# Second mask matmul moved to POOL as a selection, rows sent by eight heads, spare banks in the first and last row, narrow bias products

### What is the reference?

```python
x = L0_attn_x                                            # (8, 256, 128)
x = _layernorm(x + _L0_attn_ref(x, ...), axis=-1)        # 16 heads of 8, softmax over all keys
x = _layernorm(x + _L0_ffn_ref(x, ...), axis=-1)         # top 2 of 8 experts, silu
x = _layernorm(x + _L1_attn_ref(x, ...), axis=-1)        # 16 heads of 64, rotary, causal, one latent of 64
x = _layernorm(x + _L1_ffn_ref(x, ...), axis=-1)         # row g: (x W1[g]^T + b1[g]) W2[g]^T + b2[g]
```

```python
scores = jnp.einsum('bhsd,bhtd->bhst', q, k) / jnp.sqrt(jnp.float32(D))
causal = jnp.triu(jnp.full((S, S), -jnp.inf, dtype=jnp.float32), k=1)
probs = jax.nn.softmax((scores + causal[None, None]).astype(jnp.float32), axis=-1)
```

### What does the change do?

Five things change together; the strings in ORDER are new for every engine.

1. The matmul that adds the mask in the second pass of the second attention is gone. After the exponential, POOL sets the weights of future keys to zero in the two 128x128 blocks on the diagonal (affine_select, 128x256 elements for each head, 128 of them), and the product with the latent rows waits for POOL (past3) where it waited for ScalarE.
2. Keys and queries of the second attention go through DRAM by eight heads: the first eight are put and fetched without a wait for the other eight, and one put takes the place of two.
3. In the first and the last row, every second expert and every second projection uses a spare bank (PC in row 0, PA in row 7) in place of PB.
4. The bias products are made 32 partitions wide, four side by side, in one bank, copied by ScalarE, written to DRAM and read back broadcast to 128 partitions.
5. The weights are loaded in the order x, w1, proj, ffn, att3, w2 (w2 and att3 stood before ffn).

```diff
-                for n in ("x", "w1", "proj", "w2", "att3", "ffn"):
+                for n in ("x", "w1", "proj", "ffn", "att3", "w2"):
...
-        w_banks = [PB[:, 0], PB[:, 1], PC[:, 0], PC[:, 1], PCo[:], PC[:, 0], PC[:, 1], PCo[:]]
+        w_banks = [PB[:, 0], PB[:, 1], PC[:, 1], PCo[:], PC[:, 1], PCo[:], PC[:, 1]]
+        spare = {0: PC, B - 1: PA}
+        def up_bank(b, e):
+            return (spare[b] if b in spare and e % 2 else PB)[:, 0]
+        def proj_banks(b, n):
+            return spare[b] if b in spare and n % 2 else PB
+        def before(b, n):
+            return n - 1 if b in spare else n
...
# SyncE
+                for j in range(4):
+                    sp.dma_start(bc_rows[:, j:j + 1].rearrange("a j d -> j a d"),
+                                 bc_parts[32 * j:32 * j + 1].rearrange("p (a d) -> p a d", a=2)).then_inc(bc_put, 16)
+                yield
+                sp.wait_ge(bc_put, 16 * 4)
+                sp.dma_start(bc[:].rearrange("p b d -> p (b d)"),
+                             bc_rows.rearrange("a j d -> (a j d)").unsqueeze(0).to_broadcast([P, B * D])).then_inc(bc_moved, 16)
...
-                            for e in range(2):
-                                sp.dma_start(rows_[e, :, :, :, ch, :].rearrange("h p j n -> (p j) h n"), hl[:, e, ch]).then_inc(put, 16)
+                            sp.dma_start(rows_[ch].rearrange("e h p j n -> (p j) (e h) n"), hl[:, ch].rearrange("p e h n -> p (e h) n")).then_inc(put[ch], 16)
...
-                        sp.wait_ge(k_heads_put, 16 * upto(b, 4))
+                        sp.wait_ge(k_heads_put[ch], 16 * upto(b, 1))
...
-                        sp.wait_ge(q_heads_put, 16 * upto(b, 4))
+                        yield
+                        sp.wait_ge(q_heads_put[ch], 16 * upto(b, 1))
...
# POOL, chain3
+                    for h in range(H + 3):
+                        if h < H:
+                            yield
+                            pool.wait_ge(probs3, upto(b, H, h + 1))
+                            diagonal = Pr3[:, h % 4, :].rearrange("p (a n) -> p a n", n=P)[:, 0:3:2, :]
+                            p.affine_select(diagonal, diagonal, [[0, 2], [1, P]], ALU.is_ge, zero, base=0, channel_multiplier=-1).then_inc(past3, 1)
...
# TensorE, weights
-                            mm(region, b1[:, g * OCH + o:g * OCH + o + 1].to_broadcast([P, P]), W2T[:, g * OCH + o, :], start=o == 0, stop=False)
-                        i = mm(region, ones_row[0:1, :], b2[0:1, g * D:(g + 1) * D], start=False, stop=True)
+                                mm(region, b1[:, g * OCH + o:g * OCH + o + 1].to_broadcast([P, 32]), W2T[:, g * OCH + o, :],
+                                   start=o == 0, stop=False, tile_position=(0, 32 * j))
...
# TensorE, chain2
-                            if e:
-                                pe.wait_ge(h_ready, upto(b, E, e))
+                            if before(b, e) > 0:
+                                pe.wait_ge(h_ready, upto(b, E, before(b, e)))
...
# TensorE, chain3
-                                mm(region, i16[:, h:h + 1].to_broadcast([P, P]), MT[:, q], start=False, stop=False)
-                                i = mm(PC[:, h % 2, o:o + P], i16[:], c["future_q"][:], start=False, stop=True)
+                                i = mm(region, i16[:, h:h + 1].to_broadcast([P, P]), MT[:, q], start=False, stop=True)
...
-                            pe.wait_ge(probs3, upto(b, H, 2 * p + 2))
+                            pe.wait_ge(past3, upto(b, H, 2 * p + 2))
```

More of the change, by code:

```diff
@@ L33 @@
 ORDER = {
[L34 to L60, removed]
+    "pe": "000111111111111110110w1w111011111111111111111w1w10w101w011w211212212212222211222112212112111112112121112"
+           "11111121112111110011033333113321121211122332211221122113221132212113211323111113111321123121111133312133"
+           "33331213011302333330333332111221112233233312112233221332213122113223121143141111311331412121413214111113"
+           "32131403343031231333113320333333311332311112213331123232312221122132213322332214321143314131113341331131"
+           "41211322111111434121333303102133113332033333333131133211311212111322133112231221133212142211422332243324"
+           "33411123132311311231411411112313333313213331312333333333332111312121312312033221102231212312123202134211"
+           "24112111431131141112421111113321313234334333333213333213331313333333321112233312233322113221132211322113"
+           "22113223123113311411314231134213211114311124121131331433423333333133133333333333233322233424243434323223"
+           "2222433333324232323323333333233232332332332333333343434333434333333334433333333333333333333333334444444",
@@ new lines @@
+    "dve": "w0011111111111111111www0w0111101111111101111221122222222222222121221121121211112122222222222111011110331"
+           "31111331131122131122222222222222112112131213121112332333223233322221112121112111101221111212112222222222"
+           "22221123143231323112131211132034434342232343243224443333242111444122110141111121112411112121122222222222"
+           "22211241231323112303123341423443332423333433324442422444421112142111201111121112111011211211222222212212"
+           "12222111323342343424242332433422332444332433232334442111214221114212111111111211211222222222222221142113"
+           "21312131203144023423422432342444334232133333332241144422142111211111111121212222222222222213321312131213"
+           "12131211213343344224323432343223334224442241444211424111111111132324344322223424243432222222224343423422"
+           "33333333244424222242222222244434343433343344433333343333444444444444444444444",
@@ new lines @@
+    "act": "000w0ww1w0111011111111111111w1w0w00w2w222222222222222221112121111111211112111212000222222222222222121121"
+           "12111111121211311133213333332330203333330332332322232323222222222221211111111121211112111310432330332333"
+           "33033333332233322333232222222222222121111111111212113111413213330332033332303333333323323322322221221121"
+           "21221221222121211111411112133333323333233333323333332322323202202222220221211211211111112112111112433332"
+           "33332333323333333332223332232222222222221211111121121111112121311332433333332333333333333332322222222222"
+           "24232232332333333233233333233323323233433333333333333333333333334",
@@ new lines @@
+    "pool": "0w0wwww00ww0w0001122222222222020201122222222233230303333230123333133333233332332222222224003323330133333"
+           "13333433323332333322222222243200343333203133333133333332333233222222222400233333432333132333333133032333"
+           "33222222222402333323433323313333331333233332322222222224332333334333333213333333313332242222323323323333"
+           "433333323323323332334333343333333333333333333344",
+    "sp": "00000000000ww2220202200220022222022200022022242220002242202022200222422222000022422222222222422242222222"
+           "244",
@@ L95, in build @@
         bc = sb("bc", [P, B, D])
+        bc_rows = nc.dram_tensor("bc_rows", (2, 4, D), F32).ap()
+        bc_parts = sb("bc_parts", [P, 2 * D])
         w1s = sb("w1s", [P, 2, E, FI], F16)
@@ L108, in build @@
         k_rows = nc.dram_tensor("k_rows", (2, 4 * HD0, G, 4, S), F16).ap()
-        k_heads, q_heads = (nc.dram_tensor(n, (2, 2, 32, 4, 2, 2 * S), F16).ap() for n in ("k_heads", "q_heads"))
+        k_heads, q_heads = (nc.dram_tensor(n, (2, 2, 2, 32, 4, 2 * S), F16).ap() for n in ("k_heads", "q_heads"))
         Q4 = sb("Q4", [P, G, S], F16)
@@ L188, in build @@
         w_high, w_low = sem("weights_high"), sem("weights_low")
-        k_heads_put, q_heads_put = sem("k_heads_put"), sem("q_heads_put")
+        k_heads_put, q_heads_put = ([sem(f"{n}_{8 * i}_on_put") for i in range(2)] for n in ("k_heads", "q_heads"))
         KA_moved, QH_moved, QL_moved = ([sem(f"{n}_{8 * i}_on_moved") for i in range(2)] for n in ("KA", "QH", "QL"))
+        bc_put, bc_moved = sem("bc_put"), sem("bc_moved")
         stored = sem("stored")
@@ L213, in build @@
         nm3T, nm3T_kept, scores3, probs3 = sem("nm3T"), sem("nm3T_kept"), sem("scores3"), sem("probs3")
+        past3 = sem("past3")
         pv3, pv3_kept, sums3_added, rsum3_ready, sums3_back = sem("pv3"), sem("pv3_kept"), sem("sums3_added"), sem("rsum3_ready"), sem("sums3_back")
@@ L227, in build @@
             "proj": ["w_kup", "w_kvd", "wq1", "wkvT", "cos", "sin"],
-            "att3": ["future_k", "future_q", "pairsel", "low1", "both1", "w_vup", "w_o1"],
+            "att3": ["future_k", "pairsel", "low1", "both1", "w_vup", "w_o1"],
             "ffn": ["W1", "W2T", "b1", "b2"],
@@ L265, in _, with weights @@
             load(sp, "x0", "qkv")
+            def weights():
+                yield
+                sp.wait_ge(s_wcopy, len(w_banks))
+                for j in range(4):
[5 more added lines that the diff above has]
+                             bc_rows.rearrange("a j d -> (a j d)").unsqueeze(0).to_broadcast([P, B * D])).then_inc(bc_moved, 16)
             def chain0():
@@ L300, in chain2 @@
```

(125 more changed lines are left out.)

### What does the profiler show before the change?

One profiled execution on the slowest core, in us unless ns is written; L12 is line 12 of the kernel. 1 busy time (PEld: TensorE's weight loads), 2 busy tenths in 40 slices (PEclk: granted clock), 3 DMA queues, 4 the chain that ended last, 5 costly groups with the idle time before them and its releaser, 6 DMA issues.

```text
span 707.3 us, 15999 instructions
## 1 busy us (share of the span) xinstructions
PE 619.5 (88%) x6388; PEld 475.2 (67%) x6388; DVE 482.8 (68%) x1053; ACT 321.8 (46%) x667; POOL 218.4 (31%) x311
## 2 busy tenths in 40 slices
PE   2585998769999999999999999999999999797964
PEld 1133885538677867777778687778786778575644
DVE  2534624897697888787978697968897847836222
ACT  1081227226645555555455545564555463350420
POOL 6612012432253234322532243215322332330111
PEclk9998899969999999999999999999999999999985
DMA  4883000454327032802352224503530252155000
GB/s 121 251 349 72 1 1 1 131 138 101 88 76 190 20 86 77 204 16 63 98 155 63 53 66 123 140 21 105 154 85 31 69 155 55 46 149 114 8 1 8
DMA packets 37674, 65.21 MB, mean 92 GB/s; under 512 B 4816, under 2 KB 28528, under 8 KB 36256
## 3 DMA queue, kind: packets, MB, share of 16 engines
q1 hardware_dynamic: 35744, 54.25, 29.0%
q0 software_dynamic: 1856, 9.94, 3.8%
HBM read 43.72 MB, written 20.45 MB: 91 GB/s over the span
## 4 chain that ended last, share of the span: by engine, by line
PE 66%; DVE 14%; issue 9%; ACT 4%; POOL 4%; DMA 2%; SPq 1%; POOLq 0%; DVEq 0%; ACTq 0%
PE PB L971 11%; PE PCo L1090 6%; PE PB L1012 5%; PE PAo L942 4%; PE PCo L1118 4%; PE PCo L1096 4%; PE PA L926 4%; PE PA L908 3%; PE PC L1075 3%; PE PC L1077 2%; PE PC L1076 2%; DVE mx L774 2%; PE PC L1054 2%; DVE mx L639 2%; PE PC L1078 2%
## 5 line engine op out<-in xcount | busy, mean ns | idle before, releaser
L639 DVE TENSOR_REDUCE mx<-PA 128x2 f32<-128x512 f32 x128 | 84.2, 684 | 19.7 <-PE PA L908 18.7
L489 ACT ACTIVATE Pr<-PA 128x512 f32<-128x512 f32 x128 | 71.1, 600 | 21.6 <-PE PA L926 21.2
L553 ACT ACTIVATE Pr<-PC 128x384 f32<-128x384 f32 x128 | 62.4, 492 | 35.8 <-PE PC L1078 30.3
L422 POOL TENSOR_TENSOR ysum<-ysum,y 128x256 f32<-128x256 f32 x56 | 40.6, 725 | 111.8 <-ACT y L520 111.8
L774 DVE TENSOR_REDUCE mx<-PC 128x3 f32<-128x384 f32 x128 | 66.1, 551 | 7.9 <-PE PC L1055 6.7
L1012 PE MATMUL PB<-c_w,hT 128*128 128x128 f32 x512 | 69.0, 278 | 0.7 <-DVE hT L699 0.4
L1075 PE MATMUL PC<-KQ 128*128 128x256 f16 (+1 forms) x256 | 64.1, 250 | 2.0 <-issue 2.0
L699 DVE SCALAR_TENSOR_TENSOR hT<-hT,PB 128x512 f32<-128x512 f32 x64 | 43.5, 679 | 30.8 <-ACT hT L511 30.2
L1012 PEld LDWEIGHTS PB<-c_w,hT 128*128 128x128 f32 x512 | 63.1, 194 | 1.9 <-DVE hT L699 1.1
L1077 PE MATMUL PC<-MT,c_i 128*128 128x256 f16 (+1 forms) x256 | 63.6, 248 | 0.0
L1076 PE MATMUL PC<-KQ 128*128 128x256 f16 (+1 forms) x256 | 63.6, 248 | 0.0
(11 more groups left out here) (190 smaller groups left out, 1325.9 us busy)
## 6 DMA issues: line engine op xcount, KB each, us to landing
KQ<-q_heads SPq DMA_DIRECT2D x64, 256.0 KB, 6.4
k_heads<-khl SPq DMA_DIRECT2D x32, 256.0 KB, 2.5
q_heads<-qhl SPq DMA_DIRECT2D x32, 256.0 KB, 2.5
KQ<-k_heads SPq DMA_DIRECT2D x16, 512.0 KB, 5.6
Km<-k_rows SPq DMA_DIRECT2D x8, 512.0 KB, 4.9
Km<-k_rows SPq DMA_DIRECT2D x8, 256.0 KB, 5.5
KQ<-in_W POOLq DMA_DIRECT2D x1, 2048.0 KB, 11.8
rot<-in_W2T POOLq DMA_DIRECT2D x1, 2048.0 KB, 14.6
```

Of the source, the lines that this page charges most:

```text
L489: s.activation(Pr[:, h % 8, :], PA[:, h % 2, :], ACT.Exp, scale=SCALE0).then_inc(probs, 1)
L639: v.reduce_max(mx[:, :, h], PA[:, h % 2, :].rearrange("p (t k) -> p t k", t=T), AX.X).then_inc(smax_read, 1)
```

### What were the times without the change?

| what | value |
|---|---|
| median of 3 runs | 709.35 us (709.18 to 715.16) |
| profiled execution, its own time | 709.14 us |
| its span in the trace | 707.3 us |
| granted TensorE clock, mean | 0.96 |
| busy: TensorE matmul, VectorE, ScalarE, POOL | 88%, 68%, 46%, 31% |
| matmuls of the second pass's mask (L1078) | 256, mean 221 ns |
| chain that ended last, by engine | PE 66%, DVE 14%, issue 9%, ACT 4%, POOL 4% |

### What was expected?

The prediction took TensorE to bound the kernel from about 200 us on. It summed 11 (mask) + 8 (bias products) + 4 (start) - 3 (POOL's selection) to a gain of 20 us, so 689 us, between 677 and 702 us.

### Did it help?

Change in run time: -2.8%.

The changed kernel takes 691.67 us (median of 4 runs, 686.63 to 694.19) against 710.37 us for the kernel before in the same comparison. The ratio is 0.9716, with a 95% interval of 0.9642 to 0.979: a gain of 18.7 us by the medians. The profiled execution is the longest of the four, 694.19 us with a span of 692.4 us, so the two traces show only 15 of these 18.7 us. Times and intervals are those of fast runs alone: one run of the kernel with wide bias products was slow, at 1939.96 us, and is left out of its median, which would be 701.97 us with it, 10.3 us above the changed kernel.

What follows compares the result with a forecast made beforehand.

Steps and rivals of the forecast that it cites:

- TensorE bounds the middle, so what leaves it there leaves the time.: From about 200 us on: TensorE's matmuls busy 97.17 of 100 us, VectorE 80.08, POOL 30.98, so removed TensorE work shortens the time.
- 11 of these 14 us count, the rest lies at the start or is taken up by new waits.: Second attention's mask: 256 matmuls at about 0.055 us of TensorE's queue make 14 us, of which 11 were counted as gain.
- 12 us of bias products fall to about 4, a gain of 8.: Bias products on the chain: eight at 1.50 us, together 12 us; four side by side should leave about 4.
- Row 0's spare banks, the halves by eight heads and the new order of loads bring 4 us.: At the start: these, with keys and queries earlier, should fill some idle time, 4 us gained.
- POOL's selection costs 3 us by its waits.: Second attention: at 0.72 us each, selections fit, but the product waits for them and POOL's other steps come later; 3 us lost.
- The feared case of 1.5 us for one selection: Second attention: POOL becomes the bound in 64 pairs of heads, about 735 us; slower by over 1% had chance 0.07.
- Nothing is gained in the last row by its spare bank.: Last row: the spare banks feed an attention that waits for the banks of the row before, so nothing was counted.
- Two heads of its second pass: Last row: two heads take 2.70 us, and four matmuls less should make that about 2.5.

### Why was the prediction right, and which term was wrong?

The forecast was 689 us, 20 us gained; 691.67 us were measured, 18.7 us gained. **The main cause is work taken from TensorE, by two edits: with the second pass's mask matmul put back alone (and POOL's selection, which zeroes the weights of future keys in its place, left out) the kernel took 702.95 us, 11.3 us more; with the bias products (b1 by W2 plus b2, made once at the start) 128 partitions wide again alone it took 700.73 us, 9.1 us more; with both back it took as long as the kernel before (ratio 1.0018, 0.9982 to 1.0055).** All else in the change leaves nothing in sum.

- *TensorE bounds the middle, so what leaves it there leaves the time.* Right. Taking the mask matmul from the kernel before, with nothing else changed, gave 14.3 us, against 14.1 us for 256 starts 0.055 us apart. The listed 0.22 us of each matmul would have promised four times that.
- *11 of these 14 us count, the rest lies at the start or is taken up by new waits.* Borne out as far as the runs resolve it. In the new order, the kernel with the mask matmul and without the selection took 702.95 us and the one without both 689.41 us, 13.5 us by the medians. In their traces, counted from row 1's shift product (the matmul that brings in the negated maxima of its first attention), before which neither mask nor selection runs, the two are 10.6 us apart (544.3 and 533.7 us to the end).
- *12 us of bias products fall to about 4, a gain of 8.* The mechanism was right and the size a little low: they fell from 12.04 to 2.73 us, and the kernel gained 9.1 us by it, since row 0's expert step stands directly behind them in the new order. Narrow products in the old order were not tried.
- *Row 0's spare banks, the halves by eight heads and the new order of loads bring 4 us.* This is the step that failed. With the mask matmul and the wide bias products back, everything else together was worth nothing (712.06 against 709.56 us, an interval from 1.3 us gained to 3.9 us lost). Single parts of it are worth much: without row 0's spare bank the changed kernel took 701.84 us, 10.2 us more, because TensorE then waits 3.7 us for VectorE between two projections. But something in the rest gives that back, and the traces show where: with both edits undone, row 1's shift product starts 5.2 us sooner than in the kernel before, and the six rows from there to row 7's take 361.64 us against 355.76. With the mask matmul alone back they take 361.65 us, and TensorE idles 13.6 against 9.7 us; 3.5 us of that are waits of the first attention's scores for VectorE's maxima, which the old order doesn't have there.
- *POOL's selection costs 3 us by its waits.* The small size stands, the sign isn't resolved: leaving the selection out gave 689.41 us, 2.3 us less, with intervals that overlap almost wholly. Counted from row 1's shift product to the end, the trace without it has 533.7 us, and three with it and without the mask have 537.2 (the changed kernel), 534.3 (wide bias products) and 534.1 us (no spare bank in row 0). In the trace TensorE's matmuls wait for it three times, 1.2 us in all, and its weight loads nine times, 6.5 us. It was costed at 0.72 us like a two-operand sum and took 0.42 us, so two of them and a sum of 0.46 us need 1.3 us of the 2.47 us of a pair of heads. The feared case of 1.5 us for one selection, which would have made POOL the bound, was far away. Its 735 us come out only if the mask's 11 us are counted as gained all the same (709 + 49 - 23); with POOL as the bound they would not be, and the same sum gives some 746 us.
- *Nothing is gained in the last row by its spare bank.* Not tried alone. Two heads of its second pass came down from 2.70 to 2.47 us, as forecast (2.5).

The terms as measured by the medians, 13.5 for the mask, 9.1 for the narrow products, -2.3 for the selection and -2.5 for the rest, add up to 17.8 us, and 18.7 were measured; each is known to a few us only. That the forecast came so near is in part luck: the rest, counted too high by some 6 us, was nearly balanced by the mask, the narrow products and the selection, which were counted 2.5, 1.1 and 0.7 us too low in what they bring.

Which part of the rest makes the new order slower in the middle stays open. It is not row 0's spare bank, as the six rows take 354.97 us without it and 355.76 us with it; the order itself and the transfers by eight heads weren't taken apart further, and the chains of the two kernels stand at different offsets there.

### What carries over to other kernels?

Where one engine is busy for 97% of a stretch, an operation is worth the distance from its start to the next start, not its listed duration: 0.055 us instead of 0.22 us here, which for 256 matmuls forecast 14.1 us where their removal from the kernel before gave 14.3 us. A landmark reached early proves nothing about the end: the changed kernel led by 18.7 us at row 0's latents (its first product with wkvT), but with the mask matmul and the wide bias products back it still led by 8.6 us there and by nothing at the end. Only putting the edits back, alone and together, told the parts from one another. A product whose result is the same on every partition needs no full width: the bias products, 32 columns wide in four tiles side by side, took 2.73 instead of 12.04 us.

### What did the runs show of the hardware that was not expected?

POOL's in-place selection over 128x256 elements takes 0.42 us, less than its two-operand sum of the same size (0.725 us) by 0.3 us. And the clock was lower after a hole in TensorE's work: before the change, TensorE was busy for 3.97 us between 60 and 70 us, and the granted clock of the next 10 us was 0.63 of full speed; with the hole filled (9.75 us busy) it stayed at 1.00. What that is worth in time was not measured.
